# Four-layer pre-activation stack on one core: passages between layers split between engines, first input by positions loaded as weights, column order in the third layer

### What is the reference?

```python
x = x + attention(gn(x), w1, b1, w2, b2, w3, b3, alpha)      # layer 0
x = x + scan_w(gn(x), Wc1, cb1, prelu_a)                     # layer 1: over columns
x = x + attention(gn(x), ...)                                # layer 2
x = x + scan_h(gn(x), Wc3, cb3)                              # layer 3: over rows

def attention(x, ...):          # per image, positions p = h*w
    e1 = relu(w1 @ xf + b1); e2 = relu(w2 @ xf + b2)         # 64 x 256
    assembly = relu(w3 @ xf + b3)                            # 512 x 256
    attn = softmax(e1.T @ e2)                                # 256 x 256
    return alpha * (xf @ attn.T) + assembly

def scan(x, Wc, b):             # 15 steps forward, then 15 steps back
    y = act(Wc @ prev + b)      # PReLU in layer 1, ReLU in layer 3
    cur = y + x_i
```

### Which lines change?

- Layer 0: the raw input also comes in by positions (`xT`, 2 MB more to load) and serves as the weights of the output products. The 8 transposes of each image and the two copies behind them go. The norm is put back behind the products: their result is multiplied by rstd, and VectorE adds a shift (`shifted`, 4 operations per image). One product of block 1 and one of block 3 are issued earlier. TensorE's loop over images is written out in this layer.
- Layer 2: positions are in column order, as in layer 0. The copies of the transposed probabilities and the residual put them back into row order.
- Output blocks have a bank each, and VectorE makes output and statistics strip by strip.
- The first normalisation of a layer uses (x - mean) * rstd, so it needs the power but not the product -mean * rstd. The power of 4 columns is made in two halves of 2.
- Scan passages: VectorE makes the last image's inputs of steps 1 and 2 (`EARLY`); ScalarE makes the rest, in layer 1 half of it before the inputs of the first two steps and half behind them.
- Fewer products of zeros in most places, all in bank 3, but 13 in place of 9 at the start.
- VectorE's small constants are made ahead of the first normalisation.

```diff
@@ -40,11 +40,13 @@
-WARM_STATS = [9, 6, 12, 6]
-WARM_MEANS = [3, 3, 3, 3]
-WARM_VARIANCES = [11, 11, 9, 11]
+WARM_STATS = [13, 4, 9, 4]
+WARM_MEANS = [2, 3, 3, 3]
+WARM_VARIANCES = [3, 5, 6, 5]
+WARM_BANK = [3, 3, 3, 3]
...
-            return xw.rearrange("p w k (n h) -> p n k h w", n=N)[:, n]
+            return xw.rearrange("p w k (n h) -> p n k w h", n=N)[:, n]
+        def by_rows(l, v):
+            return v if l == 0 else v.rearrange("p (h w) -> p w h", w=T)
+        def in_order(l, v):
+            return v if l == 0 else v.rearrange("p (w h) -> p w h", h=T)
...
         def o_bank(m):
-            return bank[(4, 4, 5, 6)[m]][:, (0, POS, 0, 0)[m]:(POS, 2 * POS, POS, POS)[m]]
+            return bank[(4, 7, 5, 6)[m]][:, 0:POS]
...
+            for n in range(N):
+                sp.dma_start(xT[:, n], a["xT"][:, n]).then_inc(s_xT[n], 16)
             sp.dma_start(wc[1][:], a["wc1"]).then_inc(s_wc[1], 16)
             sp.dma_start(w12[2][:], a["w12_2"]).then_inc(s_w12[2], 16)
...
@@ -312,17 +332,21 @@
                     mm.then_inc(s.e_mm, 1)
                     if not first:
                         pe.wait_ge(s.x_done, n * K)
-                    for pc in range(PC):
-                        for k in range(K):
-                            mm = nc.tensor.transpose(bank[6 + pc][:, k * P:(k + 1) * P],
-                                                     xn[h][:, k, pc * P:(pc + 1) * P], ident[:])
-                        mm.then_inc(s.xnT_mm, 1)
+                    if l == 2:
+                        for pc in range(PC):
+                            for k in range(K):
+                                mm = nc.tensor.transpose(bank[6 + pc][:, k * P:(k + 1) * P],
+                                                         xn[h][:, k, pc * P:(pc + 1) * P], ident[:])
+                            mm.then_inc(s.xnT_mm, 1)
                     if first:
                         if l == 0:
                             pe.wait_ge(s_w3[l], 16)
                         else:
                             pe.wait_ge(s_signed3, K)
+                    ahead = 1 if l == 0 else 0
                     relu_branch(xn[h], 0, False)
+                    relu_branch(xn[h], 1, False, range(ahead))
                     pe.wait_ge(s.e_ready, (n + 1) * 4)
                     for ic in range(PC):
                         rows = slice(ic * D, (ic + 1) * D)
@@ -333,33 +357,41 @@
                         group_means(l, 1)
                     if last:
                         group_means(l + 1, 0)
-                    relu_branch(xn[h], 1, True)
+                    relu_branch(xn[h], 1, True, range(ahead, K))
                     if first:
                         group_variances(l, 1)
                     if last:
                         group_variances(l + 1, 0)
                     relu_branch(xn[h], 2, False)
+                    relu_branch(xn[h], 3, False, range(ahead))
                     pe.wait_ge(s.p_ready, (n + 1) * PC)
                     for jc in range(PC):
                         for ic in range(PC):
                             mm = nc.tensor.transpose(bank[1 - jc][:, ic * P:(ic + 1) * P],
                                                      prob[:, ic, jc * P:(jc + 1) * P], ident[:])
                         mm.then_inc(s.pt_mm, 1)
-                    relu_branch(xn[h], 3, True)
-                    pe.wait_ge(s.xnT_copied, (n + 1) * PC)
+                    relu_branch(xn[h], 3, True, range(ahead, K))
+                    if l == 0:
+                        pe.wait_ge(s_xT[n], 16)
+                    else:
+                        pe.wait_ge(s.xnT_copied, (n + 1) * PC)
                     pe.wait_ge(s.pt_copied, (n + 1) * PC)
+                    by_position = xT[:, n] if l == 0 else xnT
                     for m in range(K):
                         for jc in range(PC):
                             mm = nc.tensor.matmul(o_bank(m),
-                                                  xnT[:, jc, m * P:(m + 1) * P], probT[:, jc],
+                                                  by_position[:, jc, m * P:(m + 1) * P], probT[:, jc],
                                                   start=(jc == 0), stop=(jc == PC - 1))
-                        if m:
-                            mm.then_inc(s.o_mm, 1)
+                        mm.then_inc(s.o_mm, 1)
                         if m == 1:
                             pe.wait_ge(s.r_ready, (n + 1) * K)
-                images(pe, image)
+                if l == 0:
+                    for n in range(N):
+                        image(n, n % 2, first=n == 0, last=n == N - 1)
...
                                              bias=par[D:2 * D, b12:b12 + 1]).then_inc(s.e_ready, 1)
-                    act.wait_ge(s.xnT_mm, n * PC + 1)
-                    nc.scalar.copy(xnT[:, 0], bank[6]).then_inc(s.xnT_copied, 1)
+                    if l == 2:
+                        act.wait_ge(s.xnT_mm, n * PC + 1)
+                        nc.scalar.copy(xnT[:, 0], bank[6]).then_inc(s.xnT_copied, 1)
...
-            def scan_inputs(l, xr, r, ns):
+            def scan_inputs(l, xr, r, ns, t0, ks=range(K)):
                 act.wait_ge(scan[l].bias, r + 1)
                 for n in ns:
-                    for k in range(K):
+                    for k in ks:
                         c = n * K + k
-                        nc.scalar.activation(inb[:, 1:, k, n * T:(n + 1) * T], xr[:, 1:, k, n * T:(n + 1) * T],
+                        nc.scalar.activation(inb[:, t0:, k, n * T:(n + 1) * T], xr[:, t0:, k, n * T:(n + 1) * T],
                                              ACT.Identity, bias=bmr[:, c:c + 1], scale=rstd[:, c:c + 1])\
                             .then_inc(scan[l].inb, 1)
...
                 s = scan[1]
                 act.wait_ge(s_sign, 1)
-                act.wait_ge(s.inb, NC)
+                scan_inputs(1, xw, 1, (N - 1,), EARLY, range(K // 2))
+                act.wait_ge(s.inb, NC - K)
+                act.wait_ge(s.early, K + 1)
                 step_inputs(0, 1, 0)
                 step_inputs(1, 2, 1)
-                with act.Fori(0, (T - 4) // 2) as i:
+                scan_inputs(1, xw, 1, (N - 1,), EARLY, range(K // 2, K))
+                act.wait_ge(s.inb, NC)
+                with act.Fori(0, (T - 1 - EARLY) // 2) as i:
                     for h in range(2):
-                        step_inputs(i * 2 + 2 + h, i * 2 + 3 + h, h)
+                        step_inputs(i * 2 + EARLY - 1 + h, i * 2 + EARLY + h, h)
                 step_inputs(T - 2, T - 1, 0)
...
             def normalise_first(l):
-                dve.wait_ge(norm[l].done, 1)
                 for k in range(K):
+                    dve.wait_ge(norm[l].rstd, k * 2 // K + 1)
                     dst = xn[0][:, k]
                     if l == 2:
                         dst = dst.rearrange("p (t j) -> p t j", t=T)
-                    nc.vector.tensor_scalar(dst, image_in(l, 0)[:, k], rstd[:, k:k + 1], nmr[:, k:k + 1],
-                                            ALU.mult, ALU.add).then_inc(att[l].xn_ready, 1)
+                    nc.vector.tensor_scalar(dst, image_in(l, 0)[:, k], gmean[:, k:k + 1], rstd[:, k:k + 1],
+                                            ALU.subtract, ALU.mult).then_inc(att[l].xn_ready, 1)
             def attention(l, alpha):
                 s = att[l]
                 def image(n, h, first=False, last=False):
-                    dve.wait_ge(s.xnT_mm, n * PC + 2)
-                    nc.vector.tensor_copy(xnT[:, 1], bank[7]).then_inc(s.xnT_copied, 1)
+                    if l == 0:
+                        dve.wait_ge(s_shift, 1 if first else 2)
+                        for m in range(K):
+                            nc.vector.tensor_scalar(shifted[:, m], x0[:, n, m], shift[:, bass.ds(n * K + m, 1)],
+                                                    sign[:, 0:1], ALU.add, ALU.mult).then_inc(s.shifted, 1)
+                    if l == 2:
+                        dve.wait_ge(s.xnT_mm, n * PC + 2)
+                        nc.vector.tensor_copy(xnT[:, 1], bank[7]).then_inc(s.xnT_copied, 1)
                     dve.wait_ge(s.s_mm, n + 1)
                     nc.vector.reduce_max(mx[:], scores.rearrange("p (c j) -> p c j", c=PC), AX_X)\
                         .then_inc(s.chain, 1)
@@ -618,65 +662,75 @@
                         dve.wait_ge(s.r_ready, n * K + m + 1)
                         dst, r, x = rx[:, m], rel[:, m], image_in(l, n)[:, m]
                         if l == 2:
-                            dst, r = (v.rearrange("p (t j) -> p t j", t=T) for v in (dst, r))
-                        if l == 2:
+                            dst, r = by_rows(l, dst), r.rearrange("p (w h) -> p w h", h=T)
+                        if l == 0:
+                            dve.wait_ge(s.shifted, n * K + m + 1)
+                            nc.vector.scalar_tensor_tensor(dst, r, sign[:, 0:1], shifted[:, m], ALU.mult, ALU.add)\
+                                .then_inc(s.rx_done, 1)
```

(183 more changed lines are left out.)

27 lines of the change are left out of this document (13 added, 14 removed).

### Where does the old version spend its time?

One profiled execution on the slowest core, in us unless ns is written; L12 is line 12 of the kernel. 1 busy time (PEld: TensorE's weight loads), 2 busy tenths in 40 slices (PEclk: granted clock), 3 DMA queues, 4 the chain that ended last, 5 costly groups with the idle time before them and its releaser, 6 DMA issues.

```text
span 273.0 us, 11058 instructions
## 1 busy us (share of the span) xinstructions
PE 262.0 (96%) x4536; PEld 225.0 (82%) x4539; DVE 167.7 (61%) x634; ACT 99.1 (36%) x229; POOL 64.9 (24%) x94
## 2 busy tenths in 40 slices
PE   6989999999979999999999999999998999999996
PEld 1668888888479999999984888788885799999995
DVE  2695454555667777777778863563668455555553
ACT  2144544545653342433320655638339200000000
POOL 0109200004222233333331040000040432333442
DMA  7990000000000000000000000000000000002122
GB/s 232 413 371 7 0 0 2 1 0 0 0 5 4 0 0 0 0 0 0 0 1 0 0 0 2 1 1 0 2 0 0 2 0 0 0 19 70 66 77 77
DMA packets 4479, 9.25 MB, mean 34 GB/s; under 512 B 624, under 2 KB 3056, under 8 KB 3952
## 3 DMA queue, kind: packets, MB, share of 16 engines
q1 hardware_dynamic: 4176, 8.53, 8.4%
q10 hardware_dynamic: 288, 0.52, 0.6%
HBM read 6.96 MB, written 2.10 MB: 33 GB/s over the span
## 4 chain that ended last, share of the span: by engine, by line
PE 82%; DVE 8%; ACT 4%; issue 2%; DMA 2%; POOL 1%; POOLq 0%; ACTq 0%; DVEq 0%
PE banks L377 44%; PE banks L298 18%; PE banks L354 7%; PE banks L310 5%; DVE st L543 3%; PE banks L317 2%; ACT xn L455 2%; PE banks L270 2%; PE banks L329 2%; DMA x<-in_x 2%; PE banks L345 1%; POOL rstd L830 1%; ACT rel L468 1%; PE banks L286 1%; PE banks L279 1%
## 5 line engine op out<-in xcount | busy, mean ns | idle before, releaser
L377 PE MATMUL banks<-state,wc 128*64 128x64 f32 x3840 | 121.5, 224 | 1.5 <-DVE state L717 1.5
L377 PEld LDWEIGHTS banks<-state,wc 128*64 128x64 f32 x3840 | 116.9, 138 | 6.3 <-issue 1.6
L298 PE MATMUL banks<-xn,w 128*128 128x256 f32 x256 | 60.9, 383 | 0.0
L298 PEld LDWEIGHTS banks<-xn,w 128*128 128x128 f32 x256 | 46.4, 190 | 6.5 <-issue 1.3
L695 DVE SCALAR_TENSOR_TENSOR state<-banks,negb,inb 128x64 f32<-128x64 f32 x116 | 29.2, 281 | 25.4 <-PE banks L377 23.8
L830 POOL TENSOR_TENSOR rstd<-gvar,mhalf 128x4 f32<-128x4 f32 (+1 forms) x8 | 14.6, 1827 | 121.9 <-DVE gvar L576 121.9
L712 DVE SCALAR_TENSOR_TENSOR sloped<-banks,par,share 128x64 f32<-128x64 f32 x116 | 27.6, 280 | 16.0 <-PE banks L377 16.0
L354 PE MATMUL banks<-probT,xnT 128*128 128x256 f32 x128 | 29.5, 381 | 0.8 <-ACT rel L468 0.8
L354 PEld LDWEIGHTS banks<-probT,xnT 128*128 128x128 f32 x128 | 24.2, 190 | 4.8 <-ACT rel L468 1.6
L717 DVE SCALAR_TENSOR_TENSOR state<-sloped,bent,banks 128x64 f32<-128x64 f32 x112 | 26.1, 276 | 0.0
L498 ACT COPY banks<-inb 128x256 f32 (+1 forms) x29 | 10.9, 376 | 38.3 <-DVE state L717 36.2
(11 more groups left out here) (76 smaller groups left out, 210.8 us busy)
## 6 DMA issues: line engine op xcount, KB each, us to landing
w<-in_w SPq DMA_DIRECT2D x2, 1024.0 KB, 9.9
wc<-in_wc SPq DMA_DIRECT2D x2, 1024.0 KB, 13.2
result<-xh SPq DMA_DIRECT2D x15, 128.0 KB, 1.8
x<-in_x SPq DMA_DIRECT2D x3, 512.0 KB, 8.3
x<-in_x ACTq DMA_DIRECT2D x1, 256.0 KB, 4.6
x<-in_x SPq DMA_DIRECT2D x1, 256.0 KB, 4.4
w<-in_w ACTq DMA_DIRECT2D x1, 256.0 KB, 5.0
w<-in_w SPq DMA_DIRECT2D x1, 256.0 KB, 11.3
```

Of the source, the lines that this page charges most:

```text
L298: mm = nc.tensor.matmul(bank[2 + m // 2][:, m % 2 * POS:(m % 2 + 1) * POS], w3[l][:, k, m * P:(m + 1) * P], xn_s[:, k], start=(k == 0), st ...
L377: mm = nc.tensor.matmul(bank[K * h + m][c:c + TILE, 0:COLS], wc[l][:, k, m * P + c:m * P + c + TILE], state[:, h, k], start=first and not ...
```

### How long did it take before?

| what | value |
|---|---|
| measured time, median of 3 | 274.9 us |
| profiled execution, its own time | 274.79 us |
| profiled execution, span | 273.0 us |
| granted TensorE clock | 1.00 |
| PE (products) busy | 262.0 us, 96% |
| PEld (weight loads) busy | 225.0 us, 82% |
| VectorE busy | 167.7 us, 61% |
| ScalarE busy | 99.1 us, 36% |
| GpSimd busy | 64.9 us, 24% |
| read and written | 6.96 MB and 2.10 MB |

### What was predicted before the run?

TensorE was taken to bound both attention layers and both scans, with waits for other engines in the passages between. Seven gains, 1.8 + 0.5 + 1.2 + 0.2 + 1.4 + 0.8 + 0.6 = 6.5 us, gave 268.4 us, range 266.0 to 271.4.

### Faster or slower?

Run time went down by 2.6%.

The changed kernel took 268.17 us (median of 4 runs, 267.52 to 268.49) against 275.16 us for the kernel before beside it: ratio 0.9743, 95% interval 0.9723 to 0.9763. It is faster by 2.6%, about 7.0 us. The profiled execution has a span of 266.3 us, 6.7 us less.

The account below looks back on a forecast made before the run.

Parts of the forecast that it names:

- the first scan's passage: Passage into the first scan: half the power and two of four input activations leave the path, gaining 1.4 us.
- Layer 0, images 1 to 3: Attention layer 0: dropping eight transposes an image would give 2.6 us, taken as 1.8 us because of ScalarE's normalisations.
- Tails of both attention layers: Ends of attention layers 0 and 2: pipelining by strips gains 0.6 us for the two.
- Image 0: Layer 0's first image, bound by VectorE: constants and a copy leave, four 0.41 us shifts enter; gains 0.5 us.
- the rival: Four passages: few warming products let TensorE's clock fall in each, losing 8 us, giving 276.4 us; chance of slower 0.04.
- the transposed input: Loading it (2 MB) comes behind the first input and should not be waited for.
- Layer 2: Attention layer 2: images 1 and 2 gain 1.2 us as normalisation nears 590 ns; its passage in gains 0.2 us.
- Second scan's passage: Passage into the second scan: fewer zeros and the half power let its steps start about 0.8 us earlier.

### Why was the prediction right in its time, and where a term was wrong?

The forecast was 268.4 us (266.0 to 271.4); the kernel took 268.2 us. That it came so close is in part luck: six of the seven terms together came out 0.8 us above their forecast, and the seventh, the first scan's passage, 0.58 us below.

**The main cause.** The kernel is faster by 2.6% because work left the engine that set the pace in each stage. The largest single part is TensorE's in layer 0: eight transposes of 0.87 us an image. Put back alone, with nobody reading them, they made images 1 and 2 take 14.40 us instead of 13.55 and the kernel 270.3 us instead of 268.2. The second is layer 2's order of positions: with rows again ScalarE's normalisation took 823 ns instead of 592, images 1 and 2 took 14.88 and 14.97 us instead of 14.23, and the kernel 270.1 us. The rest comes from the passages between the layers: by the traces, the products of zeros of both scans' passages, put back, cost about 1.0 us, and the powers in one piece 0.9 us. These two do not simply add, since with the zeros put back the first steps waited for the zeros and no longer for the power. VectorE's early inputs, the output strips and the constants made ahead were not put back alone; what each gives is not shown.

**Layer 0, images 1 to 3: right, for image 3 by luck.** I took 1.8 us instead of the full 2.6, because ScalarE normalises the next image just before the last branch activations, and one product had been moved ahead of them. Without the tail behind image 3 the gain was 1.83 us. In images 1 and 2 it was as I thought: they gained 0.69 and 0.67 us of 0.87, and the output products took 3.63 us instead of 3.45, with a wait of TensorE's weight loads for ScalarE's activations in the middle. Image 3 gained 0.47 us, for another reason: no image follows it. From its scores to its last branch products TensorE took 5.54 us instead of 5.17, and the chain now runs through VectorE's maximum and variances (57.71 to 59.48 us). Before, the four products of a branch block (eight instructions) covered VectorE's work there; now it is three (six), since one had been issued ahead.

**Tails of both attention layers: 0.89 us for 0.6.** From ScalarE's last branch activation to the next statistics' product layer 0 took 4.84 us instead of 5.15 and layer 2 4.77 instead of 5.35. With rows again in layer 2 its tail took 4.94 us, so 0.17 us of that gain belongs to the order of positions.

**Image 0: right in sum (0.66 us for 0.5) by two errors that cancelled.** The forecast was that VectorE bounds this image and gains 0.5 us. Where the clock stayed up, in the execution with GpSimd's addition moved, image 0 ended at 25.41 us instead of 26.67 before: 1.26 us, 0.17 of it because its first load came earlier. The term was too low: the four shifts took 1.28 us in a row, where I had put four times 0.41, and the normalisation started 0.82 us behind the power's start instead of 1.42. In the changed kernel's profiled execution the clock took about half of it back, by a way I had only given as the rival. TensorE stood idle from 8.81 to 9.89 us behind 3 products of zeros, and the granted clock was 0.54 in the mean from 9.8 to 13.5 us: nearly all of it at the lower of the two levels, 1.2 GHz, then 2.4 GHz again. Eight embedding products took 3.65 us instead of 1.97. Most of that was hidden: VectorE's maximum started at 16.40 us, and with full clock it would have started behind VectorE's own statistics and shifts, as in the execution that kept the clock, at 15.80 us. With eleven zeros put back the clock stayed up and the time was 267.9 us, the same within the intervals.

That 3 zeros instead of 11 bring the clock down is not shown. The changed kernel's four executions had a mean clock of 0.993 three times and 0.999 once, and with eleven zeros put back all four had 0.999 or 1.000. But the other variants, which kept the three zeros there, had 0.993 or 0.994 in only 4 of 21 executions, and two of them, with the same instructions in this stretch, kept 1.00 in their profiled ones. The kernel before, with eleven zeros, had 0.994 in 3 of the 14 executions beside the variants; where in the span is not recorded. The Trainium skill, TensorE: Matmul & The Clock Gate, section "Part 1: The HAM clock gate", says that the number of products that run slow at a kernel's start differs from run to run; the traces here show such a difference for a later fall.

I had feared that the clock falls in all four passages and costs 8 us. In the profiled execution it fell in one of four, cost 1.7 us of products there, and about 0.6 us in time.

I had also said that the transposed input, 2 MB more, should not be waited for. In no trace did TensorE wait for it. But VectorE waited for the loads of the images, which were issued ahead of it, in three of the seven traces of the changed kernel and its variants (0.3, 0.6 and 1.0 us, between 9 and 18 us) and not in that of the kernel before. Whether the 2 MB slow these loads was not tested.

**Layer 2: right for the images, low for the passage.** Images 1 and 2 gained 0.66 us each, as much as ScalarE had held TensorE; the normalisation came down to layer 0's duration, 820 to 592 ns. The cost of the other side is hidden: ScalarE's copy of the transposed probabilities, which now turns the order, takes 591 instead of 372 ns. The passage in gained 0.4 us by the trace for 0.2 forecast: the first normalisation starts 4.53 us behind the statistics' start instead of 4.82, and 0.1 us more comes from VectorE's normalisation, which reads in runs too (406 ns instead of 493). The Trainium skill, Advanced Engine Details and Errata, section "SBUF Cachelines", says that the core's memory is read in lines of 16 bytes and that leaving a line costs; the direction agrees, 820 ns at a stride of 1,024 bytes against 592 ns in runs of 64 bytes.

**First scan's passage: the term that was wrong.** I forecast 1.4 us, for half a power and two of four input activations off the path; it gained 0.82 us. The path got shorter up to the first sloped branch, which started 5.54 us behind the statistics' product, where before it was 6.83: 1.29 us of the 1.4. But as everything came earlier, GpSimd's addition for the last step's input, which had ended before this point, now ran beside VectorE's first step, and a sloped branch that reads two tensors from the core's memory took 750 ns instead of 275, while the addition took 0.81 us instead of 0.73. With that addition moved behind the first step, no branch took over 281 ns and the passage, from the statistics' product to the second step, took 6.35 us instead of 6.83 in the changed kernel and 7.65 before: 1.30 us gained, close to the forecast. So the collision is 0.48 us of the missing 0.58. The later sloped branches, whose first tensor lies in the accumulation banks (PSUM), meet a GpSimd addition of 0.61 us and still take 277 ns. The Trainium skill, SBUF — State Buffer, section "SBUF: two separate sides", says that a GpSimd operation that reads that memory and a VectorE operation with two inputs there take turns for a port pair, each for its whole instruction; the 750 ns agree, as they end 0.07 us behind GpSimd's addition.

**Halving the power** was worth less than half of its time, which I had not worked out: GpSimd takes 0.70 us for two columns, 1.02 us for four. In one piece again, the passage into layer 0 and those into both scans lost 0.31 to 0.32 us each, and the passage into layer 2 nothing, as VectorE's statistics end there behind the power.

**Second scan's passage: right.** 0.79 us for 0.8. The first step starts 0.98 us earlier, and 0.16 us goes to a gap inside the first step, as the second half of the states comes later.

### What carries over to other kernels?

Ask of each removed piece what its engine would wait for next: here the transposes, put back, cost their whole time in images where TensorE set the pace, and by the medians of the times little in the first image, where VectorE did. When a passage is shortened, list what the other engines do in the stretch that the critical work now moves into, since work that used to be over can now stand beside it. And filling products need to end before the first real one: 11 of them held both scans back. Where the clock falls in some executions, compare several of each kernel before a change is blamed: here the kernel before had such executions too.

### What did the runs show of the hardware?

- The power of GpSimd has a large fixed part: 0.70 us for 128x2, 1.02 us for 128x4, 2.4 to 2.7 us for 128x12 (an estimate from the first two: 0.4 us and 0.16 us a column).
- VectorE's operation on two tensors of 128x64 beside GpSimd's addition of 128x256 took 750 instead of 275 ns, while the same operation with one tensor in the accumulation banks, beside such an addition of 0.61 us, took 277 ns.
- After 1.09 us without products, behind only 3 products of zeros, the granted clock was down in some executions (0.54 in the mean over 3.7 us) and not in others of nearly the same code; eight products then took 3.65 us instead of 1.97.
- ScalarE's copy from an accumulation bank takes 372 ns in order and 591 ns when it turns rows and columns of 16.
